# Two-layer graph network on one core: one branch on the sign with its arms written out, and support products, GpSimd work and edge cells moved

### What is the reference?

```python
h = relu(layernorm(x))                       # x: 4096 x 128, adj: 4096 x 4096, sparse, values 0.05 to 1, none below 0
x = x + relu(adj @ (h @ W) + b)              # first layer
h = relu(layernorm(x))
# second layer, A = adj without its diagonal, 3 heads
node_support = A @ h
edge_output = gru(node_support, h, edge weights)
for each head:                               # hW = h @ W_k
    hp, hm = (A > 0) @ hW, (A < 0) @ hW
    e_plus  = leaky_relu([hp, hm] @ a);  e_minus = leaky_relu([hm, hp] @ a)
    att = softmax(where(A > 0, e_plus, where(A < 0, e_minus, -9e15)), axis=1)
    edge_support += (att * A) @ hW
node_output = gru(edge_support / 3, h, node weights)
x = x + diag(adj) * edge_output + diag(adj) * node_output
```

### Which lines change?

On VectorE and TensorE the program branches once on the sign, ahead of the first mask stage, and each arm is written out; on TensorE up to the end of the second mask stage, on VectorE to the end of the program. In the arm without negatives VectorE takes the flag for wide scores ahead of the second mask sums and branches there, again with both arms written to the end, so that the tile loop of VectorE stands four times in the program instead of twice. The fill around the guards has 16 support products instead of 12, support ends by the plan at tile 243 instead of 236, the edge cell of the last column starts at tile 23 instead of 20, and the copied support sum has two buffers. GpSimd takes its part of the cells ahead of the cleaning of the support's diagonal blocks, and that cleaning four tiles ahead instead of six.

```diff
@@ -56,9 +56,9 @@
 DEN_AT = 10
 RING = 4
 NS = NT * NC
-FILL_Z, FILL_LN, FILL_T, FILL_U, FILL_E, FILL_G = 2, 8, 2, 4, 16, 12
+FILL_Z, FILL_LN, FILL_T, FILL_U, FILL_E, FILL_G = 2, 8, 2, 4, 16, 16
 FILL = FILL_Z + FILL_LN + FILL_T + FILL_U + FILL_E + FILL_G
-SUP_END = 236
+SUP_END = 243
 
 
 def support_plan():
@@ -78,6 +78,10 @@
     return plan, done
 
 
+def edge_at(c):
+    return 20 if c < NC - 1 else 23
+
+
 def support_tile(s):
     return (s // NT * QT + QT + s) % NT
 
@@ -206,6 +210,7 @@
         nn, es, hTc, gate_r = slots[0:3], slots[4], slots[5:7], slots[7]
         gate_z = slots[3]
         cand, mix, y_edge, ot, cell_n = [over((CH,)) for _ in range(5)]
+        sup = (sup0, over((CH,)))
         assert place[0] <= NT * N
 
 
@@ -595,19 +600,18 @@
                 pe.wait_ge(u_pos_ready, 1)
                 pe.wait_ge(u_neg_ready, 1)
                 mask_products(mvU, 21, 0)
+                support(range(at, at + FILL_E))
+                pe.wait_ge(w_pos_ready, 1)
+                pe.wait_ge(w_neg_ready, 1)
+                mask_products(mvW, KG * 3, NT)
             with pe.Else():
                 pe.wait_ge(u_pos_ready, 1)
                 pe.wait_ge(diag_zero, NC)
                 code_products(mvU, 21, 0)
-            support(range(at, at + FILL_E))
-            at += FILL_E
-            with pe.If(negatives > 0):
-                pe.wait_ge(w_pos_ready, 1)
-                pe.wait_ge(w_neg_ready, 1)
-                mask_products(mvW, KG * 3, NT)
-            with pe.Else():
+                support(range(at, at + FILL_E))
                 pe.wait_ge(w_pos_ready, 1)
                 code_products(mvW, KG * 3, NT)
+            at += FILL_E
 
 
             def heads(T):
@@ -688,14 +692,14 @@
                         inputs(1, es)
                     if it == 16:
                         turn_y(c - 1)
-                if it == 20:
+                if it == edge_at(c):
                     if c > 0:
                         pe.wait_ge(ot_ready, c)
                     pe.wait_ge(hT_in, (c + 1) * 16)
                     hidden(0, c)
-                if it == 21:
+                if it == edge_at(c) + 1:
                     pe.wait_ge(sup_taken, c + 1)
-                    inputs(0, sup)
+                    inputs(0, sup[c % 2])
 
             for T in range(NS):
                 c, it = T // NT, T % NT
@@ -808,9 +812,9 @@
 
             def take_support(c):
                 act.wait_ge(sup_done, c + 1)
-                if c > 0:
-                    act.wait_ge(ni_done, 2 * c - 1)
-                nc.scalar.copy(sup, bank[SUP][:, :]).then_inc(sup_taken, 1)
+                if c > 1:
+                    act.wait_ge(ni_done, 2 * c - 3)
+                nc.scalar.copy(sup[c % 2], bank[SUP][:, :]).then_inc(sup_taken, 1)
 
             take_support(0)
             act.wait_ge(flags_ready, 1)
@@ -878,9 +882,9 @@
                         candidate(1, 2 * c)
                     if it == 21:
                         store_out(c - 1)
-                if it == 23:
+                if it == edge_at(c) + 3:
                     gates(0, 2 * c + 1)
-                if it == 26:
+                if it == edge_at(c) + 6:
                     candidate(0, 2 * c + 1)
 
             act.wait_ge(hb_ready, 1)
@@ -1030,14 +1034,14 @@
                                                    code, ONE_FP8, ALU.is_equal, ALU.mult)
                 last.then_inc(mask_ready, 1)
 
-            def mask_sums(turn0, cols, dst):
+            def mask_sums(turn0, cols, dst, some_neg):
                 def take(n, b):
                     dve.wait_ge(mask_used, n + (turn0 + MASKS + 1))
                     at = dst[:, n:n + 1, :] if isinstance(n, int) else dst[:, ds(n, 1), :]
                     nc.vector.tensor_reduce(at, bank[MASK_BANKS[b]][:, 0:cols].rearrange("p (c r) -> p c r", r=3),
                                             AX.X, ALU.add).then_inc(sums_taken, 1)
 
-                with dve.If(negatives > 0):
+                if some_neg:
                     dve.sem_inc(dve_idle, 1)
                     make_masks(0, 0, turn0)
                     with dve.Fori(0, NT // 2 - 1) as i:
@@ -1082,91 +1086,88 @@
...
+            def scores_and_windows(some_neg):
+                mask_sums(0, 21, scores, some_neg)
...
+                window_weights(0, pos, arg_ready, exp_ready, w_pos_ready)
+                if some_neg:
+                    dve.wait_ge(w_pos_ready, 1)
+                    window_weights(1, neg, arg_neg_ready, exp_neg_ready, w_neg_ready)
...
+                nc.vector.tensor_copy(tops[:, 72:74].bitcast(I32), tops[:, 70:72]).then_inc(flags_ready, 1)
...
+            def guards(some_neg):
+                mask_sums(NT, KG * 3, wsum, some_neg)
...
+                for k in range(HEADS):
+                    nc.vector.tensor_tensor(gdiag[k].rearrange("p (q j) -> p q j", j=P), ident[:, None, :].to_broadcast([P, QT, P]),
+                                            ng3[:, 0:QT, k:k + 1].to_broadcast([P, QT, P]), ALU.mult).then_inc(gdiag_ready, 1)
+
+
+            def wide_guards():
                 wo = Chain(dve, wide_own, dve_idle)
                 dve.wait_ge(g_spread, HEADS)
 
@@ -1212,9 +1213,6 @@
                                 wait=(k == HEADS - 1))
                     nc.vector.reciprocal(wide_args, wide_args).then_inc(wide_rows, 1)
                     dve.wait_ge(wide_stored, c * (32 * HEADS) + 32 * HEADS)
-            with dve.Else():
-                dve.sem_inc(dve_idle, 1)
-
 
             def edges_in(T):
                 c, g, n = T // NT, T % NT // GRP, T // GRP
@@ -1298,13 +1296,13 @@
                         mixture(2 * c, mix)
                     if it == 19:
                         output(c - 1)
-                if it == 23:
+                if it == edge_at(c) + 3:
                     dve.wait_ge(ni_done, 2 * c + 1)
                     hidden_n(0)
-                if it == 24:
+                if it == edge_at(c) + 4:
                     dve.wait_ge(act_gate, 4 * c + 1)
                     before_tanh(2 * c + 1, IN_N)
-                if it == 28:
+                if it == edge_at(c) + 8:
                     mixture(2 * c + 1, y_edge)
 
             def last_node():
@@ -1361,19 +1359,43 @@
                 last_node()
 
 
-            so, do = Chain(dve, signed_own, dve_idle), Chain(dve, den_own, dve_idle)
-            signed_edges = dve.value_load(is_signed, min_val=0, max_val=1)
             start = own.at
-            with dve.If(signed_edges > 0):
-
-                so.step(nc.vector.tensor_copy(kept, pos))
-                nc.vector.memset(pos, 0.0).then_inc(hb_ready, 1)
-                all_tiles(True)
+            with dve.If(negatives > 0):
+                so, do = Chain(dve, signed_own, dve_idle), Chain(dve, den_own, dve_idle)
+                scores_and_windows(True)
+                dve.wait_ge(flags_ready, 1)
+                wide = dve.value_load(is_wide, min_val=0, max_val=1)
+                signed_edges = dve.value_load(is_signed, min_val=0, max_val=1)
+                guards(True)
+                with dve.If(wide > 0):
+                    wide_guards()
+                with dve.Else():
+                    dve.sem_inc(dve_idle, 1)
+                at = own.at
+                with dve.If(signed_edges > 0):
+                    so.step(nc.vector.tensor_copy(kept, pos))
+                    nc.vector.memset(pos, 0.0).then_inc(hb_ready, 1)
+                    all_tiles(True)
+                own.at, do.at = at, 0
+                with dve.Else():
+                    dve.sem_inc(hb_ready, 1)
+                    all_tiles(False)
             own.at = start
-            do.at = 0
             with dve.Else():
+                do = Chain(dve, den_own, dve_idle)
+                scores_and_windows(False)
                 dve.sem_inc(hb_ready, 1)
-                all_tiles(False)
+                dve.wait_ge(flags_ready, 1)
+                wide = dve.value_load(is_wide, min_val=0, max_val=1)
+                at = own.at
+                with dve.If(wide > 0):
+                    guards(False)
+                    wide_guards()
+                    all_tiles(False)
+                own.at, do.at = at, 0
+                with dve.Else():
+                    guards(False)
+                    all_tiles(False)
 
 
         @block.gpsimd
@@ -1438,17 +1460,17 @@
                 c, it = T // NT, T % NT
                 if T + 8 < NS and (T + 8) % NT == (T + 8) // NT * GRP and T + 8 >= NT:
                     clean((T + 8) // NT)
-                for s in plan[min(T + 6, NS - 1)] if T + 6 < NS else ():
-                    if s % NT >= NT - QT and s % GRP1 == 0:
-                        clean_support(s // GRP1)
                 if c > 0:
                     if it == 11:
                         difference(2 * c, c - 1)
                     if it == 13:
                         pool.wait_ge(y_ready, 2 * c)
```

(85 more changed lines are left out.)

### Where does the old version spend its time?

One profiled execution on the slowest core, in us unless ns is written; L12 is line 12 of the kernel. 1 busy time (PEld: TensorE's weight loads), 2 busy tenths in 40 slices (PEclk: granted clock), 3 DMA queues, 4 the chain that ended last, 5 costly groups with the idle time before them and its releaser, 6 DMA issues.

```text
span 1361.5 us, 14215 instructions
## 1 busy us (share of the span) xinstructions
PE 1306.5 (96%) x5060; PEld 612.7 (45%) x5060; DVE 990.9 (73%) x1654; ACT 690.9 (51%) x1013; POOL 70.5 (5%) x56
## 2 busy tenths in 40 slices
PE   6999999988889999999999999999999999999987
PEld 2444444485734444444444444444344444444432
DVE  6333343423389697987989798888879798987996
ACT  5565655400056455554656565555546555554652
POOL 0000000000002100110000000000001000000100
PEclk9999999958989999999999999999899999999999
DMA  8888898816344533634443363355344443534100
GB/s 289 290 299 293 300 306 289 299 58 196 131 142 158 175 131 130 218 131 154 164 162 115 132 224 131 119 164 186 111 132 170 139 155 127 182 132 147 62 16 8
DMA packets 71456, 230.26 MB, mean 169 GB/s; under 512 B 6800, under 2 KB 20560, under 8 KB 63184
## 3 DMA queue, kind: packets, MB, share of 16 engines
q1 hardware_dynamic: 64848, 222.97, 48.6%
q10 hardware_dynamic: 6528, 6.29, 1.3%
HBM read 222.85 MB, written 6.39 MB: 168 GB/s over the span
## 4 chain that ended last, share of the span: by engine, by line
PE 79%; DVE 8%; issue 7%; DMA 4%; SPq 1%; ACT 1%; POOL 0%; DVEq 0%; ACTq 0%; POOLq 0%
PE bank L619 39%; PE bank L496 13%; PE bank L529 13%; PE bank L587 4%; DMA ring<-in_adjT 4%; DVE big L1255 3%; DVE big L1247 3%; PE bank L660 3%; PE bank L671 2%; PE bank L666 2%; PE bank L673 1%; ACT big L845 1%; PE bank L503 1%; PE bank L516 0%; SPq L361 0%
## 5 line engine op out<-in xcount | busy, mean ns | idle before, releaser
L619 PE MATMUL bank<-big,h 128*128 128x512 f32 x1536 | 702.9, 597 | 16.5 <-DVE big L1255 15.2
L845 ACT ACTIVATE big<-big,vecs 128x512 f32<-128x512 f32 x768 | 498.6, 713 | 269.2 <-DVE big L1247 269.0
L619 PEld LDWEIGHTS bank<-big,h 128*128 128x128 f32 x1536 | 291.2, 191 | 393.4 <-issue 365.1
L1255 DVE TENSOR_TENSOR big<-big 128x1536 f32<-128x1536 f32 x256 | 448.0, 1750 | 23.5 <-ACT big L845 23.4
L1247 DVE TENSOR_SCALAR big<-big,caps 128x512 f32<-128x512 f32 x768 | 354.8, 515 | 10.2 <-issue 9.6
L529 PE MATMUL bank<-ring,h 128*128 128x512 f32 x512 | 255.8, 596 | 1.0 <-POOL ring L1409 0.6
L496 PE MATMUL bank<-ring,S 128*128 128x512 f32 x512 | 230.2, 601 | 15.4 <-DVE S L949 9.5
L729 ACT ACTIVATE big<-ring 128x1024 fp8e4<-128x1024 f32 x128 | 134.2, 1056 | 86.2 <-DMA ring<-in_adjT 84.0
L496 PEld LDWEIGHTS bank<-ring,S 128*128 128x128 f32 x512 | 94.2, 191 | 134.2 <-issue 98.7
L529 PEld LDWEIGHTS bank<-ring,h 128*128 128x128 f32 x512 | 97.1, 192 | 120.1 <-issue 117.5
L954 DVE TENSOR_TENSOR wsum<-wsum,big 128x512 uint32<-128x512 uint32 x64 | 44.2, 691 | 95.1 <-ACT big L729 94.7
(11 more groups left out here) (157 smaller groups left out, 406.4 us busy)
## 6 DMA issues: line engine op xcount, KB each, us to landing
ring<-in_adjT SPq DMA_DIRECT2D x256, 512.0 KB, 5.2
big<-in_adjT SPq DMA_DIRECT2D x64, 1024.0 KB, 4.8
big<-rden_scratch SPq DMA_DIRECT2D x8, 768.0 KB, 12.3
big<-guard_scratch SPq DMA_DIRECT2D x7, 768.0 KB, 9.0
work<-in_x SPq DMA_DIRECT2D x8, 256.0 KB, 5.9
x_scratch<-work ACTq DMA_DIRECT2D x8, 256.0 KB, 5.9
hT_scratch<-work ACTq DMA_DIRECT2D x8, 256.0 KB, 5.3
S<-hT_scratch SPq DMA_DIRECT2D x8, 256.0 KB, 4.7
```

Of the source, the lines that this page charges most:

```text
L619: last = nc.tensor.matmul(bank[k][:, :], h[:, it, :], wgt[:, T % RING, k, :], start=(it == 0), stop=(it == NT - 1))
L845: nc.scalar.activation(expo[:, T % 2, k, :], args[:, T % 2, k, :], ACT.Exp, bias=scores[:, it, k:k + 1]).then_inc(e_ready, 1)
L1255: nc.vector.tensor_tensor(wgt[:, T % RING, :, :], expo[:, T % 2, :, :], edges[:, None, :].to_broadcast([P, HEADS, CH]), ALU.mult).then_inc ...
```

### How fast was the old version?

| | before |
|---|---|
| time, median of three | 1358.78 us |
| profiled execution, its own time | 1363.33 us |
| span of the profile | 1361.5 us |
| TensorE busy | 1306.5 us, 96% |
| VectorE busy | 990.9 us, 73% |
| ScalarE busy | 690.9 us, 51% |
| GpSimd busy | 70.5 us, 5% |
| mean granted clock of TensorE | 0.978 |
| TensorE's waits for weights of a tile (line 1255) | 15.2 us in 9 waits, the longest 6.4 |
| share of TensorE in the chain that ended last | 79% |

### What happened to the run time?

Change in run time: -1.5%.

The changed kernel takes 1339.77 us (median of four runs, 1336.89 to 1341.23) against 1359.65 us for the kernel before (1357.11 to 1361.63); the ratio is 0.985, with a 95% interval of 0.983 to 0.988. The time lies inside the predicted range, 3 us under the predicted 1343 us.

What follows compares the result with a forecast made beforehand. TensorE was taken to bound the kernel from the start of the attention tiles to their end, losing time in gaps ahead of them. Terms 5.5 + 1 + 6.4 + 1.5 + 1.5 = 16 us; 1358.8 - 16 is 1343 us, range 1336 to 1351.

Steps and rivals of the forecast that it cites:

- The branch ahead of the second mask stage: TensorE after the sixteenth support product: without the branch about 5.5 of 5.94 us issue go, plus 1 us of slow restart.
- The gap ahead of the first head products: TensorE waiting for VectorE after the guards: all 6.37 us go, plus 1.5 of 2.1 us lost to the slow restart.
- The thin end: End of the tile loop, tiles without support products: support ending at 243 gives seven more tiles a filler, counted 1.5 us.
- The second support buffer and GpSimd's order lie off the path: Copied support sum and GpSimd's work in the tiles: claimed off the path, with no term in the sum.
- The longer fill might have run out of loaded blocks: Fill around the guards: sixteen products want loads faster than twelve, the ring may run dry, giving 2 to 4 us back.
- The longer program might have stalled engines by loading instructions: Unrolled loop, four VectorE copies: instruction loading takes more than the gaps give, about 1365 us; chance of slower 0.03.

Runs made afterwards that it cites:

- the second measurement: The changed kernel, unaltered, measured again on the chip of the run with the support plan put back: 1341.00 us, ratio 0.985 to the kernel before.

### Why was the prediction right in its total and wrong in one step?

The prediction was a gain of 16 us, to 1343 us; the measured gain is 19.9, and 19.3 in the second measurement (1360.27 to 1341.00). The main cause of the gain is what was forecast: the run-time branches that left TensorE without work ahead of the tile loop are gone. In the two profiled executions that is 15.0 us of 26.4: 5.7 of issue, 0.9 in the second mask stage, 6.4 of waiting for the first weights and 2.1 of slow instructions behind that wait. With one branch and its arms written out put into the kernel before by themselves, the head products started at 374.03 us instead of 384.25, without a gap, the first six instructions in 2.74 us instead of 4.64, and the kernel took 1354.09 us against 1362.43. Of the two other parts, GpSimd's order pays 5 to 7 us alone and 6 to 9 when it is taken out of the changed kernel, and the plan of the support products 6.7 us when it is taken out; these overlap with what the branches' early start gives back, so they do not simply add.

- **The branch ahead of the second mask stage: right.** Forecast was that the 5.94 us of issue fall to about 0.4, and that 1 us of the slow restart behind them goes. The gap is 0.29 us after, and with only TensorE's second branch put back it is 6.37 us. The stage itself, first product to last sum, became 0.9 us shorter, though a slow stretch is still in it, behind a gap of 3.38 us. With that branch put back the kernel took 1343.62 us against 1339.77 and 1341.00, less than the gap grew, so what it is worth in time stays open. The Trainium skill, page "Runtime: NRT & Kernel Launch", section "Instruction fetch mechanics", says that a taken branch to code that has not been loaded stalls until it is fetched; by that, the gap belongs to the branch and not to the products behind it, which is what the run shows. That the time goes into loading code is not shown.
- **The gap ahead of the first head products: right in size, for a slightly different reason.** Forecast were all 6.4 us in which TensorE waited for VectorE, and 1.5 of the slow restart; the gap is zero, and the first six instructions take 2.58 instead of 4.64 us. The longer fill (16 support products instead of 12) was counted as keeping TensorE busy until VectorE is ready. It is not needed for that: with the branches changed and a fill of 12 there is no gap either. VectorE's branches were not put back by themselves; with TensorE's put back and theirs still gone this gap stayed away.
- **The thin end: right in kind, undersized.** Support products spread over seven more tiles were forecast to give 1.5 us. The waits for weights there fell from 5.4 to 1.7 us, with 1.0 us of new ones in the middle of the loop, and rose to 5.4 again with the plan of the support products put back.
- **"The second support buffer and GpSimd's order lie off the path": wrong for GpSimd's order.** This is the step that failed. The profile before already held it: VectorE waited 5.53 us for a subtraction of the edge cell by GpSimd in column 4, since GpSimd stood waiting for the load of another block whose diagonal it had to clean, and TensorE waited 3.20 us and ran slow for two groups after it. GpSimd is busy 5% of the span and its spare time hid this. Of the 8.8 us of waits for weights outside the gap ahead of the first head products, which the prediction counted under the end of the loop, 3.2 were this one. With only GpSimd's order changed the kernel took 1355.41 us against 1362.43; without that change the changed kernel took 1349.51 us. The sum had this at nothing; it is more than the 3.9 us by which the gain was forecast too small. The second buffer was not tried by itself.
- **A cost that was not foreseen.** The sum treated the parts as independent. With the branches alone changed the kernel took 1354.09 us, 7 to 8 us less than before and not the 12 by which the first head products ended earlier, as TensorE then waited 3.34 us for a cleaned block that GpSimd needed 17.41 us for, usually 0.7 to 2.5, and lost about 1.7 more in a slow restart. The plan of the support products is what avoids this, by having the cleaning of column 0 over earlier; without the plan the changed kernel took 1347.71 us instead of 1341.00, with 3.63 us of that wait, 2.9 of a slow restart, and only 2.8 us of waits for weights. So the plan was worth far more than forecast, by a mechanism that was not in the forecast. That the changed kernel kept the whole gain of the branches is luck in this sense.
- **Neither risk came.** The longer fill might have run out of loaded blocks: TensorE's fill of 16 products runs through in the chain after. The longer program might have stalled engines by loading instructions and made the kernel slower: the issue gaps inside the mask stage are about the same size (3.8 us together, before 3.3) with four copies of VectorE's tile loop as with two.

The terms, from the two profiled executions, add up: 12.1 us by the end of the first head products, 3.4 for the work moved to the fill, 6.3 for the episode in column 4, 2.9 in the other waits for weights, 24.7 of 26.4 us. Of the 12.1, 0.6 were already there ahead of the second mask stage.

### What carries over to other kernels?

In this kernel a branch at run time cost 4 to 6 us of its engine, and TensorE lost that time wherever no other work was left for it. The one branch that VectorE still has ahead of the second mask sums, where it waits for TensorE anyway, leaves no gap on TensorE. Look for "issue" in the chain of waits, and move the branch rather than fill the gap. An engine that is busy 5% can still hold up the rest, by a wait for a load that stands in its program order in front of work others need: put the work that is waited for first. After a gain ahead of a loop, look again at what now arrives early in it, as part of this one was lost 70 us later to a cleaning that had been slow before without anyone waiting for it.

### What did the runs show of the hardware that was not expected?

The cleaning of a block by GpSimd, an operation on 128x256 float32 values, takes 0.73 us at its shortest and up to 2.5 in most places. The second one of column 0 took 9.63 us in the kernel before, 12.74 with only GpSimd's order changed, 17.41 with only the branches changed and 17.07 with the plan of the support products put back:

```profile
437.72 9.63 POOL L1409 TENSOR_TENSOR ring<-ring,offI 128x256 f32<-128x256 f32 x1 [12.36 <-DMA ring<-in_adjT]
...
446.72 2.25 DVE L1255 TENSOR_TENSOR big<-big 128x1536 f32<-128x1536 f32 x1
```

In the last two VectorE ran operation after operation without a gap meanwhile, and GpSimd ended 0.58 us after VectorE had stopped. In the kernel before, whose rows these are, VectorE did not stop: GpSimd ended at 447.35 us, and the VectorE operation then running took 2.25 us instead of 1.75. The page "SBUF — State Buffer" of the Trainium skill, section "Terms", describes one pair of ports that these two engines hold exclusively, the other one blocked for the whole instruction. The trace agrees in that GpSimd got through when VectorE stopped or was itself held up; but the longest usual VectorE operation there takes 1.75 us, and GpSimd was put off over many of them, for 17 us. Loads of the row vectors were in flight in the same stretch, and no run here separates the two, so this stays a reading of the traces.

The cost of a branch was 5.94 us on TensorE (6.37 when put back) and 4.11 and 4.46 us on VectorE. After most gaps of 3 to 6 us TensorE lost about 2 us more (six instructions in 4.4 to 5.5 us instead of 2.6 to 2.7), so a gap can cost more than its length. Not every gap did: with only the branches changed, a gap of 3.34 us was followed by six instructions in 4.43 us and a granted clock of 0.72, and one of 3.04 us in the same execution by six in 2.84 us at 1.00.
